# Three-layer graph attention on one core: attention dots three groups ahead in their own layer, exponentials between gelus 2 and 3, transposed h a chunk later

## The diff under test

1. The dots of group n + 3 with the two halves of attn_w (`dots`, eight per group) are computed in chunk 2 of the step that works on group n, by the layer that uses them. Before, each step of layers 0 and 1 computed the dots of the next layer for the group just finished (`next_dots`), and layer 0 computed its own as well (`first_dots`).
2. The bias attn_b is added in the copy `copy_s`, and the negated maximum comes from one reduction (`negate=True`); the separate `add_b` and the scaling by -1 are dropped.
3. On VectorE the scores chain (`copy_s`, sums, `leaky`, `minus_max`) stands as one block in chunk 0 (before: spread over chunks 1 to 5), and `split_g(1)` ahead of `residual` and `statistics1` instead of behind them. The exponentials stand after gelu 2 (before: after gelu 6).
4. TensorE's `transpose_h` and ScalarE's `affine_h` stand in chunk 5 (before: 4).
5. Input statistics and mask belong to group n + 4, the normalised features to group n + 3, and ScalarE writes the latter after gelu 1 (before: after gelu 7).

```diff
...
                 if l > 0 and isinstance(i, int) and i == 0:
                     w1_lo(l, 6, KH)
                     w2_lo(l, 4, KH)
-                if has_features(l, i):
-                    rstd(i + 3, mv0, in_mv, ve0, rs0, in_rs)
                 if prev is not None:
                     rstd(prev, mv2, mv2_done, ve2, rs2, rs2_steps)
                 if nxt is not None:
                     split_h(nxt, 1 - p)
+                if input_group(l, i, 4) is not None:
+                    rstd(input_group(l, i, 4), mv0, in_mv, ve0, rs0, in_rs)
                 if last_of_layer(l, i):
                     w1_lo(l + 1, 3, 6)
                 split_g(at(l, i, 0), KH - 1)
...
             def exps(n):
-                act.wait_ge(max_steps, 3 * (n + 1))
+                act.wait_ge(max_steps, 2 * (n + 1))
                 after(act, et_ready, n)
                 after(act, rden_ready, n)
                 for q in range(GPI):
...
             affine_h(0, 0, 0)
             features(2)
             exps(1)
+            store_sj(2, 2)
+            load_sj(2)
             def body(l, i, p):
-                if at(l, i, 1) is not None:
-                    copy_eT(at(l, i, 1))
+                n, nxt, far, last = at(l, i, 0), at(l, i, 1), at(l, i, 2), at(l, i, 3)
                 for c in range(KH):
-                    gelu(at(l, i, 0), l, c)
-                    if c == 1 and at(l, i, 2) is not None:
-                        store_sj(at(l, i, 2), group(l, i, 2),
-                                 0 if first_scores(l, i) else 1)
-                    if c == 3 and at(l, i, 2) is not None:
-                        load_sj(at(l, i, 2))
-                    if last_of_layer(l, i):
-                        if c == 1:
+                    gelu(n, l, c)
+                    if c == 0 and nxt is not None:
+                        copy_eT(nxt)
+                    if c == 1:
+                        if input_group(l, i, 3) is not None:
+                            features(input_group(l, i, 3))
+                        if last_of_layer(l, i):
                             w1_hi_part(l + 1, 0, 2)
-                        if c == 2:
+                        if l > 0 and isinstance(i, int) and i == 0:
+                            w1_hi_part(l, 6, KH)
+                            w2_hi_part(l, 4, KH)
+                    if c == 2 and far is not None:
+                        exps(far)
+                    if c == 3:
+                        if nxt is not None:
+                            normalise1(nxt)
+                        if last_of_layer(l, i):
                             w1_hi_part(l + 1, 2, 3)
-                        if c == 5:
+                    if c == 4 and last is not None:
+                        store_sj(last, group(l, i, 3))
+                    if c == 5:
+                        if nxt is not None:
+                            affine_h(nxt, layer(l, i, 1), 1 - p)
+                        if last is not None:
+                            load_sj(last)
+                        if last_of_layer(l, i):
                             w1_hi_part(l + 1, 3, 6)
-                        if c == KH - 1:
-                            w2_hi_part(l + 1, 0, 4)
-                    if l > 0 and isinstance(i, int) and i == 0 and c == 2:
-                        w1_hi_part(l, 6, KH)
-                        w2_hi_part(l, 4, KH)
-                    if c == 3 and at(l, i, 1) is not None:
-                        normalise1(at(l, i, 1))
-                    if c == 4 and at(l, i, 1) is not None:
-                        affine_h(at(l, i, 1), layer(l, i, 1), 1 - p)
-                    if c == 6 and at(l, i, 2) is not None:
-                        exps(at(l, i, 2))
-                    if c == 7 and has_features(l, i):
-                        features(i + 3)
+                    if c == KH - 1 and last_of_layer(l, i):
+                        w2_hi_part(l + 1, 0, 4)
             steps(act, body)
...
         def _(dve):
             dve.wait_ge(s_id, 5)
-            def dots(m, g, l, start, pairs, done):
-                for k, (q, a) in enumerate(pairs, start):
-                    if k >= 2:
-                        dve.wait_ge(done, 2 * GPI * m + k - 1)
-                    nc.vector.scalar_tensor_tensor(
-                        out=junk[:, k % 2, :], in0=xs[:, g, q, :], scalar=1.0, in1=aw[:, l, a, :], op0=ALU.mult,
-                        op1=ALU.mult, accum_out=sij[:, g, a * GPI + q:a * GPI + q + 1]).then_inc(done, 1)
-            def add_b(m, g, l, done, ready):
-                dve.wait_ge(done, 2 * GPI * (m + 1))
-                nc.vector.tensor_scalar(sij[:, g, 0:GPI], sij[:, g, 0:GPI], ab[:, l:l + 1], None,
-                                        ALU.add).then_inc(ready, 1)
+            def dots(m, g, l):
+                if l:
+                    dve.wait_ge(x_done, GPI * (m - ITEMS + 1))
+                for q in range(GPI):
+                    if l == 0:
+                        dve.wait_ge(x0_done, GPI * m + q + 1)
+                    for a in range(2):
+                        k = 2 * q + a
+                        if k >= 2:
+                            dve.wait_ge(dots_done, 2 * GPI * m + k - 1)
+                        nc.vector.scalar_tensor_tensor(
+                            out=junk[:, k % 2, :], in0=xs[:, g, q, :], scalar=1.0, in1=aw[:, l, a, :], op0=ALU.mult,
+                            op1=ALU.mult, accum_out=sij[:, g, a * GPI + q:a * GPI + q + 1]).then_inc(dots_done, 1)
             def statistics0(n):
...
             def copy_s(n, g, p, l):
-                if l == 0:
-                    dve.wait_ge(s0_ready, n + 1)
-                else:
-                    dve.wait_ge(s_ready, n - ITEMS + 1)
+                dve.wait_ge(dots_done, 2 * GPI * (n + 1))
                 after(dve, t_ready, GPI * (n - 1))
-                nc.vector.tensor_scalar(ssc[:, p, :], sij[:, g, :], 1.0, None, ALU.mult).then_inc(s_copied, 1)
+                nc.vector.tensor_scalar(ssc[:, p, :], sij[:, g, 0:GPI], ab[:, l:l + 1], None, ALU.add).then_inc(s_copied, 1)
             def score_sums(n, g, p):
...
                 nc.vector.scalar_tensor_tensor(out=t[:, :, :], in0=t[:, :, :], scalar=SLOPE, in1=t[:, :, :],
                                                op0=ALU.mult, op1=ALU.max).then_inc(max_steps, 1)
-            def row_max(n):
-                dve.wait_ge(max_steps, 3 * n + 1)
-                nc.vector.tensor_reduce(tmax[:, :], t[:, :, :].rearrange("p j q -> p q j"), AX_X, ALU.max).then_inc(max_steps, 1)
             def minus_max(n):
-                dve.wait_ge(max_steps, 3 * n + 2)
-                nc.vector.tensor_scalar(negm[:, :], tmax[:, :], -1.0, None, ALU.mult).then_inc(max_steps, 1)
+                dve.wait_ge(max_steps, 2 * n + 1)
+                nc.vector.tensor_reduce(negm[:, :], t[:, :, :].rearrange("p j q -> p q j"), AX_X, ALU.max,
+                                        negate=True).then_inc(max_steps, 1)
             def reciprocal(n):
                 dve.wait_ge(exp_done, GPI * (n + 1))
...
-            def next_dots(n, g, l, a):
-                if l + 1 < L:
-                    dve.wait_ge(x_done, GPI * (n + 1))
-                    dots(n, g, l + 1, a * GPI, [(q, a) for q in range(GPI)], dots_done)
-                    if a == 1:
-                        add_b(n, g, l + 1, dots_done, s_ready)
+            def scores(n, g, p, l):
+                copy_s(n, g, p, l)
+                score_sums(n, g, p)
+                leaky(n)
+                minus_max(n)
...
             def body(l, i, p):
-                n, nxt, far, prev = at(l, i, 0), at(l, i, 1), at(l, i, 2), at(l, i, -1)
-                feat = i + 3 if has_features(l, i) else None
+                n, nxt, far, last, prev = at(l, i, 0), at(l, i, 1), at(l, i, 2), at(l, i, 3), at(l, i, -1)
+                feat, new = input_group(l, i, 3), input_group(l, i, 4)
                 for c in range(KH):
-                    if c == 3 and feat is not None:
-                        dve.wait_ge(in_bn, GPI * (feat + 1))
-                    if c == 4 and prev is not None:
+                    if c == 2 and nxt is not None:
+                        dve.wait_ge(bn1, GPI * (nxt + 1))
+                    if c == 3 and prev is not None:
                         dve.wait_ge(bn2, GPI * (prev + 1))
-                    if c == 1 and prev is not None:
-                        residual2(prev, 1 - p, layer(l, i, -1))
+                    if c == 5 and new is not None:
+                        dve.wait_ge(in_bn, GPI * (new + 1))
+                    if c not in POOL_CHUNKS and c != 1:
+                        split_g(n, c)
+                    if c == 0:
+                        if feat is not None:
+                            minus_mean(feat)
+                        if nxt is not None:
+                            reciprocal(nxt)
+                        if far is not None:
+                            scores(far, group(l, i, 2), p, layer(l, i, 2))
```

(147 more changed lines are left out.)

## What the kernel has to compute

```python
h = relu(layernorm(x))                      # x (64, 128, 256)
for l in range(3):                          # adj (64, 128, 128), D = 256, hidden 1024
    si = h @ attn_w[l, :256];  sj = h @ attn_w[l, 256:]
    scores = leaky_relu(si[:, :, None] + sj[:, None, :] + attn_b[l], 0.2)
    attn = softmax(where(adj + eye > 0, scores, -inf))
    agg = attn @ h
    y = layernorm(h + agg) * g1[l] + beta1[l]
    ff = gelu(y @ W1[l] + b1[l]) @ W2[l] + b2[l]
    h = layernorm(y + ff) * g2[l] + beta2[l]
out = x + h
```

## Baseline

| what | value |
| --- | --- |
| median of 3 runs | 1378.14 us (1377.75 to 1378.58) |
| span of the profiled execution | 1376.8 us |
| TensorE matmul (PE) busy | 1303.0 us, 95% |
| VectorE (DVE) busy | 1083.0 us, 79% |
| ScalarE (ACT) busy | 987.7 us, 72% |
| GpSimd (POOL) busy | 507.3 us, 37% |
| chain that ended last, by engine | PE 75%, issue 9%, DVE 8%, ACT 4% |
| mean granted TensorE clock | 0.988 of full speed |

### Its profile

One profiled execution on the slowest core, in us unless ns is written; L12 is line 12 of the kernel. 1 busy time (PEld: TensorE's weight loads), 2 busy tenths in 40 slices (PEclk: granted clock), 3 DMA queues, 4 the chain that ended last, 5 costly groups with the idle time before them and its releaser, 6 DMA issues.

```text
span 1376.8 us, 23212 instructions
## 1 busy us (share of the span) xinstructions
PE 1303.0 (95%) x5960; PEld 1042.0 (76%) x5960; DVE 1083.0 (79%) x3156; ACT 987.7 (72%) x1756; POOL 507.3 (37%) x549
## 2 busy tenths in 40 slices
PE   1899989898999999999999999999999999999997
PEld 1677767676777878888887888787788888878885
DVE  6789989898999888787787778779776767757755
ACT  3787667686767787777677677778767777776762
POOL 3433333233323334343332333335344343434442
PEclk9999999999999999999999999999999999999999
DMA  6101111111111002000000000000021112112112
GB/s 176 31 31 55 38 33 31 31 31 31 54 55 53 9 8 85 16 8 8 15 8 8 8 15 8 8 16 8 9 69 46 38 43 71 38 38 69 46 31 77
DMA packets 57103, 50.08 MB, mean 36 GB/s; under 512 B 14160, under 2 KB 50000, under 8 KB 57040
## 3 DMA queue, kind: packets, MB, share of 16 engines
q1 hardware_dynamic: 43792, 37.25, 8.9%
q10 hardware_dynamic: 13248, 12.16, 3.1%
HBM read 40.92 MB, written 8.48 MB: 36 GB/s over the span
## 4 chain that ended last, share of the span: by engine, by line
PE 75%; issue 9%; DVE 8%; ACT 4%; POOL 2%; DMA 1%; DVEq 0%; ACTq 0%; POOLq 0%; SPq 0%
PE U L849 32%; PE FT L867 31%; PE T L824 5%; PE T L833 3%; PE F L880 3%; DVE junk L532 2%; ACT e L408 1%; PE T L817 1%; ACT L471 1%; DVE Glo L650 1%; POOL rs L320 1%; ACT r L436 1%; DMA ab<-in_L_gnn_attn_b_dram 1%; DVE st L639 1%; POOL Hlo L342 1%
## 5 line engine op out<-in xcount | busy, mean ns | idle before, releaser
L471 ACT ACTIVATE G<-U,b1c 128x512 f32<-128x512 f32 x384 | 265.6, 692 | 327.4 <-PE U L849 322.4
L867 PE MATMUL FT<-Ghi,W2hi 128*128 128x512 f32 x768 | 312.7, 407 | 25.7 <-DVE rT L665 21.4
L650 DVE TENSOR_TENSOR Glo<-G,Ghi 128x512 fp32r<-128x512 f32 x288 | 229.7, 798 | 98.1 <-ACT Ghi L473 91.7
L867 PE MATMUL FT<-Glo,W2hi 128*128 128x512 f32 x768 | 305.9, 398 | 0.0
L867 PE MATMUL FT<-Ghi,W2lo 128*128 128x512 f32 x768 | 305.8, 398 | 0.0
L849 PE MATMUL U<-Hhi,W1hi 128*128 128x512 f32 x768 | 265.3, 426 | 2.2 <-ACT Ghi L473 1.2
L473 ACT ACTIVATE Ghi<-U,b1c 128x512 fp32r<-128x512 f32 x384 | 263.9, 687 | 0.0
L347 POOL TENSOR_TENSOR Glo<-G,Ghi 128x512 fp32r<-128x512 f32 x96 | 125.0, 1302 | 338.2 <-ACT Ghi L473 338.2
L849 PE MATMUL U<-Hlo,W1hi 128*128 128x512 f32 x768 | 242.9, 398 | 0.0
L849 PE MATMUL U<-Hhi,W1lo 128*128 128x512 f32 x768 | 242.3, 397 | 0.0
L867 PEld LDWEIGHTS FT<-Ghi,W2hi 128*128 128x128 f32 x768 | 145.5, 189 | 72.0 <-issue 26.6
(11 more groups left out here) (59 smaller groups left out, 1840.8 us busy)
## 6 DMA issues: line engine op xcount, KB each, us to landing
xin<-in_x_dram SPq DMA_DIRECT2D x32, 512.0 KB, 3.8
t<-sj_dram ACTq DMA_DIRECT2D x46, 256.0 KB, 3.2
out_dram<-xs SPq DMA_DIRECT2D x15, 512.0 KB, 5.2
adjin<-in_adj_dram SPq DMA_DIRECT2D x16, 256.0 KB, 4.0
W1raw<-in_L_gnn_W_dram SPq DMA_DIRECT2D x3, 1024.0 KB, 7.5
W2raw<-in_L_gnn_W_dram SPq DMA_DIRECT2D x3, 1024.0 KB, 10.6
aw<-in_L_gnn_attn_w_dram SPq DMA_DIRECT2D x1, 768.0 KB, 6.5
sj_dram<-sij ACTq DMA_DIRECT2D x46, 2.0 KB, 1.5
```

Of the source, the lines that this page charges most:

```text
L471: nc.scalar.activation(G[:, c % 2, :], U[:, c % 2, :], ACT.Gelu, bias=b1c[:, l, c:c + 1]).then_inc(gelu_done, 1)
L650: nc.vector.tensor_tensor(Glo[c % 4][:, :], G[:, c % 2, :], Ghi[c % 4][:, :].bitcast(F32), ALU.subtract).then_inc(glo_ready, 1)
L867: last = nc.tensor.matmul(FT[:, k, :], w[:, c, cols], g[:, :], start=(c == 0 and at_ == 0), stop=(c == KH - 1 and at_ == len(pairs) - 1))
```

## A guess before measuring

TensorE was taken to bound layers 1 and 2, with VectorE holding it up in layer 0; of about 40 us lost there 37 were counted as recovered, 1378 - 37 = 1341 us, range 1333 to 1358.

## Timing with the edit

Run time went down by 3.0%.

| what | before | after |
| --- | --- | --- |
| median | 1378.36 us (4 runs) | 1337.17 us (4 runs, 1336.89 to 1337.97) |
| ratio | 1 | 0.9701, 95% interval 0.9689 to 0.9713 |
| span of the profiled execution | 1376.8 us | 1335.1 us |
| PE / DVE / ACT / POOL busy | 95 / 79 / 72 / 37% | 96 / 83 / 74 / 38% |
| chain that ended last: PE, issue, DVE | 75, 9, 8% | 92, 1, 3% |

The kernel is 41.2 us faster. The timeline of the changed kernel, engine POOL, has the same once-per-step instruction as the earlier trace rows, the first norm of a group; columns as there.

What follows compares the result with a forecast made beforehand.

Steps and rivals of the forecast that it cites:

- the load: Layer 0: sixteen dots per step keep VectorE busy 27.4 us; the change takes out eight, leaving about 23.5, under TensorE's 26.6.
- `residual2` standing behind the dots: Layer 0: `residual2` stands behind a step's sixteen dots, so TensorE waits for VectorE's rT, 21.4 us in all.
- TensorE's 21.4 us of waits for rT: Layer 0: TensorE waits 21.4 us in all for VectorE's rT, as `residual2` stands behind sixteen dots per step.
- Of the 40 us I count 37 as recovered: Layer 0: 14 steps take about 40 us more than at 26.6 us each; 37 of these come back.
- Three of the 40 us: Part of layer 0's 40 us not counted as recovered: little slack, and stalls in first steps and at layer borders.
- can only stay or get worse: Layers 1 and 2: TensorE bounds these 32 steps of 26.6 us; the change shortens none of its own work.
- VectorE's load per step: VectorE falls from 27.4 to about 23.5 us per step in layer 0, rises from 17.1 to about 20 in layer 2.
- The term for eight dots: Layer 0: eight dots fewer per step, about 0.4 us each, take 3.2 us off VectorE.
- The way to end slower: Later h or gelu 3 behind exponentials: TensorE waits 1.5 us in 48 steps, 72 us, about 1413 us; slower: chance 0.06.

## Review

### Why the prediction was right

The forecast was 1341 us, 1333 to 1358; the time is 1337.17 us. Main cause: in layer 0 VectorE had more work per step (27.9 us busy, from two whole steps) than TensorE needs for one (26.3 us, the step of the changed kernel, in which it is busy all the time), because each step held the attention dots of two layers; the change takes one layer's eight dots out and puts what remains into an order that TensorE does not wait for. In layer 0, 14 steps went from 413.1 to 368.4 us, 44.7 us, more than the whole gain of 41.2.

- Load or order. In the old order, leaving out the eight extra dots alone took the kernel from 1378.0 to 1351.8 us; in the new order, adding eight dots again took it from 1337.2 to 1370.8 us. So the load, with all that hangs on it, is worth 26 to 34 us. The new order, with the few small operations dropped beside it, is worth 7 us with sixteen dots and 15 us with eight, what it costs at the start and the borders included (9.6 and 18.4 us in the 14 layer-0 steps alone). In the old order with fewer dots, VectorE stood idle 3.0 us per step for the input features that ScalarE wrote behind the exponentials and gelu 7. The prediction named the load, and `residual2` standing behind the dots, but counted nothing for the order; the two belong together. How the 15 us divide among features, exponentials and dropped operations no run shows.
- The prediction put TensorE's 21.4 us of waits for rT (what `residual2` writes) in layer 0 down to the dots. Four waits of 4.3 to 4.5 us, 17.5 us of the 21.4, lie where the layer-0 loop, whose body is two steps, returns to its start, and in each of them VectorE itself stood idle for about 3 us ahead of `reciprocal`, its first instruction of the body; the profile names no releaser ("issue", 11.8 us in all). One of the four in the kernel before, with the window behind it (us, busy time of PE, PEld, DVE, ACT, POOL, granted clock, DMA share, GB/s):

```profile
256.44 0.18 DVE L623 RECIPROCAL rden<-den 128x4 f32<-128x4 f32 x1 [2.98 <-issue]
...
258.32 0.76 PE L867 MATMUL FT<-Ghi,W2hi 128*128 128x512 f32 x1 [4.40 <-DVE rT L665]
```

```profile
258.20:262.60 4.40, 4.28 (x15) 3.63 (x15) 4.26 (x14) 0.00 (x0) 0.28 (x1) 0.50 0.00 0
```

  With eight dots left out in the old order layer 0 shows none of these pauses, and the changed kernel shows none; with eight dots added to the changed kernel three came back, up to 2.4 us long. So a part of what the dots are worth is these pauses, and the lower clock behind them; no run separates it, and why VectorE pauses there stays open.
- "Of the 40 us I count 37 as recovered" came out as a sum (41.2) and was wrong in its parts. Layer 0 gave 44.7, as its steps fell below the 26.6 us of the old layers 1 and 2, to 26.3. The start cost 4.6 us: ScalarE is idle for 4.1 us ahead of its first gelus, until VectorE has finished the dots of group 2 and their store is out, and TensorE then waits 3.4 us for a copy (eT) that now stands behind the first gelu. That is read from the trace; no run moved it. The borders of the layers cost 8.4 us; a copy of weights had slid behind the norm, and with it put back behind gelu 2 the kernel took 1331.5 us, 5.7 us less. Three of the 40 us were allowed for small slack, start and borders, and start and borders took 13. So it is partly luck that the forecast came so close: 14 us of gain that it did not count made up for 10 us of loss that it did not count.
- That the 32 steps of layers 1 and 2 "can only stay or get worse" failed. The step went from 26.66 to 26.33 us, which gave 9.4 us over 28 steps. TensorE's busy share of 99.9% was read as full; it hid a wait of about 0.3 us per step for gelu 7 behind the exponentials. With the table loads taken out of the old kernel, those steps fell to 26.40 us. The Trainium skill, page "Perfetto Trace Analysis", section "Identifying the Most-Contended Engine", says that matmul busy time is a poor measure of how near TensorE is to its limit, and names the share of weight loads, beside the arithmetic done, as what to use. This case agrees: in 150 us of layer 1 weight loads were busy for 121.22 us before and 122.83 us after, 1.3% more, as the pace rose by 1.3%, while matmuls went from 149.90 to 150.00.
- VectorE's load per step was put at 23.5 us in layer 0 and 20 in layer 2. It is 24.9 (80.54 of 85 us, steps of 26.3) and 23.7 (134.67 of 150). The term for eight dots, 3.2 us, was nearly right: leaving out eight in the old order took VectorE from 27.9 to 24.4 us per step. Two `add_b` went per layer-0 step where one was counted (four took 2.7 us in two steps), which should have made the load smaller still. What was missing is that other instructions got longer in the new order: a score sum 0.69 us instead of 0.46 and the mask 1.50 instead of 0.68 in layer 0, a score sum 1.44 instead of 0.45 in layer 2; they now fall beside GpSimd's work, as below. It cost nothing here: both loads stay under 26.3 us, and TensorE is busy all the time in both windows.
- The way to end slower, TensorE waiting 1.5 us per step for the later h or for gelu 3 behind the exponentials, did not come. The changed kernel's timeline in layer 1 shows both margins:

```profile
597.79 0.68 ACT L461 ACTIVATE Ghi<-U,b1c 128x512 fp32r<-128x512 f32 x1
...
598.84 0.62 PE L812 MATMUL U<-Hhi,W1hi 128*128 128x512 f32 x2
...
604.15 2.76 POOL L332 TENSOR_TENSOR Hlo<-hT,Hhi 128x512 fp32r<-128x512 f32 x2 [3.30 <-ACT Hhi L434]
...
609.04 0.63 PE L812 MATMUL U<-Hlo,W1hi 128*128 128x512 f32 x2
```

Gelu 3 ends at 598.47, 0.37 us before W1 of chunk 5 starts; Hlo, from the later h, ends at 606.91, 2.1 us before the pass that reads it. The first margin is small, but it was enough.

### What to carry to other kernels

Where layers overlap in a pipeline, count each engine's work per step and layer: work done ahead for the next layer loads the layer that is already full, and the same work done by the layer that uses it can fall into slack. A matmul engine that reads 99.9% busy can still lose time each step; compare the start-to-start distances of its matmuls with the usual one before calling a stretch saturated. When one engine waits for another, look at whether that other one was working in that time or stood idle itself. After moving work between chunks, look at the rare steps too (the start, the borders of layers): here they gave back 13 of 55 us.

### What the runs showed of the hardware

VectorE's instructions with two inputs in SBUF took longer when GpSimd ran tensor operations beside them. In layer 2 of the changed kernel the four score sums fall together with GpSimd's splits and the addition of the output (timeline, DVE and POOL):

```profile
1087.47 5.50 DVE L576 SCALAR_TENSOR_TENSOR t<-t,ssc,masked 128x128 f32<-128x128 f32 x4 [0.24 <-DVE ssc L564]
1087.70 1.31 POOL L337 TENSOR_TENSOR Glo<-G,Ghi 128x512 fp32r<-128x512 f32 x1 [1.23 <-ACT Ghi L461]
1088.97 2.44 POOL L354 TENSOR_TENSOR xs<-xs,xin 128x1024 f32 x1
1091.37 1.35 POOL L337 TENSOR_TENSOR Glo<-G,Ghi 128x512 fp32r<-128x512 f32 x1
```

In the kernel before, where they stood elsewhere and GpSimd had no instruction under way, they took 1.52 us:

```profile
1090.04 1.52 DVE L603 SCALAR_TENSOR_TENSOR t<-t,ssc,masked 128x128 f32<-128x128 f32 x4 [0.17 <-DMA t<-sj_dram]
```

At the border of layers 0 and 1 `finish2` took 5.29 us beside GpSimd's Hlo and W1lo, and 1.67 us with the copy of weights put back, when GpSimd stood idle. The Trainium skill, page "SBUF — State Buffer", section "SBUF: two separate sides", says that VectorE and GpSimd share one pair of ports, taken as a whole by one instruction, also by a VectorE instruction with two SBUF inputs beside a GpSimd instruction that reads SBUF. The rows agree in kind.

TensorE's clock fell after the wait of 3.59 us at the border; windows of the changed kernel, columns as in the windows above:

```profile
466.00:471.40 5.40, 2.67 (x12) 1.82 (x10) 5.17 (x4) 3.38 (x6) 5.11 (x4) 0.94 0.16 38
471.40:478.00 6.60, 5.74 (x17) 4.50 (x17) 6.53 (x10) 2.44 (x4) 3.69 (x2) 0.53 0.00 0
478.00:484.00 6.00, 6.00 (x29) 4.97 (x28) 3.50 (x6) 4.22 (x7) 1.30 (x1) 1.00 0.01 1
```

The mean granted clock of 0.53 is nearly all the lower level of 1.2 GHz; the window behind it is back at 2.4 GHz. The 6.6 us with the lower clock, the last 0.9 us of the wait among them, hold 17 matmuls, the 6.0 us behind them 29. So such a wait costs more than its own length. The clock was at the lower level, too, behind each of the four long waits in layer 0 of the kernel before (0.50 in the window shown above).
